# A recommender's attention kernel on Trainium2: from twelve 16-sample jobs to six 32-sample steps in the loop body

## The chip, the core and the metric

The kernel runs on one NeuronCore of one Trainium2 chip. The metric is the device time of one launch in microseconds (us), lower is better.

## The reference

Each of 2048 samples has 24 fields. A field's id picks a row of 128 values from an embedding table. Three attention layers with two heads of 64 follow, the softmax running over the 24 fields of one sample, and each layer adds its output to its input. The result is weighted by `final_w`. Beside it a small network (24*128 to 32, 32, 1) works on the embeddings.

```python
e = emb_table[ids]; att = e
for l in range(3):
    Q = (att @ Wq[l]).reshape(B, F, H, dh)
    K = (att @ Wk[l]).reshape(B, F, H, dh)
    V = (att @ Wv[l]).reshape(B, F, H, dh)
    scores = jnp.einsum('bfhd,bghd->bhfg', Q, K)
    probs = jax.nn.softmax(scores, axis=-1)
    out = jnp.einsum('bhfg,bghd->bfhd', probs, V).reshape(B, F, E)
    att = out + att
att_out = att.reshape(B, F * E) @ final_w
h = jax.nn.relu(e.reshape(B, F * E) @ W1 + b1)
h = jax.nn.relu(h @ W2 + b2)
return jax.nn.sigmoid(att_out + jax.nn.sigmoid(h @ W3 + b3))
```

All data is float32. Wq and Wk of a head are multiplied into one matrix M ahead of the loop, so a layer needs "keys" (M times the input, for each head) and "values" (Wv times the input).

## The kernel before, in words

The program is written engine by engine, with semaphores by hand: TensorE (PE), ScalarE (ACT), VectorE (DVE), GpSimd (POOL, the gathers) and SyncE (SP, loads and the store). Every engine walks the same list. An iteration takes 64 samples as `NS` = 4 sets of 16, and goes layer by layer: `JOBS` = 12 jobs of 16 samples, 32 iterations, of which the first and the last are written out and 30 are a loop.

The columns of a set are 16 samples of 24 fields, 384 in all. In `slot(i, c)` TensorE does, in this order: the output product of job c-3 (L317), the scores of job c-1 (L331), the keys of job c (L344) and its values (L357):

- **keys**: 384 columns in float32r, three passes (high part of M times high and low part of the input, low part of M times high part) for each of two heads, so 6 matmuls. ACT makes the high part (L507), DVE the low part (L655), ACT copies the result out (L563, L568).
- **values**: 4 matmuls of 128 columns, each for 4 samples padded to 32 rows. ACT copies them out (L517).
- **scores**: 16 matmuls, one a sample, 48 columns, on a quarter of the array's columns each.
- **softmax**: DVE maximum (L709) and subtraction (L718), ACT exponential (L547), DVE sum, reciprocal, product (L662, L667, L669) and a transpose in blocks of 32 (L682), which leaves `probsT`.
- **blocks**: ACT lays `probsT` into the zeroed, block-diagonal tile `blocks`, with one copy per quarter of the partitions (L537, four a job). One matmul of the output product then serves four samples.
- **output product**: 8 matmuls of 96 columns, on half of the array's columns each. DVE adds the layer's input (L701) into `attT`.

Jobs 8 to 11 are the last layer. It needs no output product: its values are one number a row (`mark_w`, L364), and DVE weighs the probabilities with them. What the residual adds to the result is weighed on DVE (L629, L636). In the same slots TensorE turns the next iteration's gathered rows (L303). The first product of the small network (L379) reads the columns of one field of all 64 samples straight out of `eT`, in which fields of a sample are neighbours, so that neighbouring columns are 32 elements apart. It is cut into three pieces of 8 matmuls, in slots 1 to 3.

A matmul on float32 operands is two records in the profile, on float32r or a transpose one.

## Time and profile before

| | before |
|---|---|
| median of 3 runs | 1320.8 us (1320.14 to 1321.12) |
| span of the profiled execution | 1318.9 us |
| PE busy | 1305.3 us (99%) |
| ACT busy | 1171.5 us (89%) |
| DVE busy | 1146.6 us (87%) |
| POOL busy | 396.3 us (30%) |

The span runs from the first to the last instruction of the profiled execution; the timed runs lie 1.9 us above it. Busy shares are averages over the span; matmuls are pipelined, so that a busy TensorE says that there was always one in flight, not that the array was full.

### The profile page before, as it was taken

To read this page: it belongs to the slowest core of one execution; us is meant where nothing else is said; L and a number is where in the kernel's file an instruction comes from. 1 tells how busy PE (TensorE), PEld (TensorE's weight loads), DVE (VectorE), ACT (ScalarE), POOL (GpSimd) and SP (SyncE) were. 2 spreads that over 40 slices of the span, in tenths; PEclk is the share of its full clock that TensorE was granted. 3 is DMA by queue.
4 is the path that set the end of the run, shared out by engine and by line. 5 is a ranking of instruction groups with operands and counts; after the bars stand their busy time and mean duration, and the time that the engine had idled before them with its cause. 6 is when DMAs were issued, how large, how long until landed. Compare 5 with 4: busy or idle time off the path is not lost.

```text
span 1318.9 us, 63693 instructions
## 1 busy us (share of the span) xinstructions
PE 1305.3 (99%) x24799; PEld 1120.1 (85%) x24799; DVE 1146.6 (87%) x3353; ACT 1171.5 (89%) x3122; POOL 396.3 (30%) x424
## 2 busy tenths in 40 slices
PE   7999999999999999999999999999999999999998
PEld 5888888888888888888888888888888888888886
DVE  4888888898888888888988888888889888888888
ACT  5899889998899998899988999988999889999887
POOL 6422333223333123332133332233321333322300
PEclk9999999999999999999999999999999999999999
DMA  3100000000000000000000000000000000000000
GB/s 80 33 15 16 24 24 24 14 12 22 24 24 19 13 16 24 24 24 14 12 22 24 24 20 12 16 24 24 24 14 12 22 24 24 20 12 16 24 2 3
DMA packets 18103, 26.94 MB, mean 20 GB/s; under 512 B 10240, under 2 KB 11928, under 8 KB 18076
## 3 DMA queue, kind: packets, MB, share of 16 engines
q0 software_dynamic: 12288, 25.19, 7.3%
q1 hardware_dynamic: 5788, 1.37, 0.5%
q8 instruction: 19, 0.31, 0.1%
q14 instruction: 8, 0.07, 0.0%
HBM read 26.53 MB, written 0.01 MB: 20 GB/s over the span
## 4 chain that ended last, share of the span: by engine, by line
PE 98%; DVE 1%; DMA 0%; SPq 0%; issue 0%; ACT 0%; ACTq 0%
PE keys_ps L344 36%; PE values_ps L357 17%; PE out_ps L317 16%; PE scores_ps L331 14%; PE dnn_ps L379 6%; PE turn_ps L303 5%; PE values_ps L364 4%; DMA b_sb<-in_L_rec_b_dram 0%; PE scores_ps L404 0%; PE out_ps L404 0%; PE dnn_ps L422 0%; PE dnn_ps L454 0%; PE turn_ps L447 0%; PE keys_ps L404 0%; DVE logit L826 0%
## 5 line engine op out<-in xcount | busy, mean ns | idle before, releaser
L278 POOL DMA_INDIRECT rows<-in_L_rec_emb_table_dram,ids_now x384 | 387.6, 1009 | 782.8 <-PE turn_ps L303 675.1
L537 ACT COPY blocks<-probsT 32x192 f32<-32x192 f32 x1024 | 357.7, 349 | 46.0 <-DVE probsT L682 37.1
L344 PE MATMUL keys_ps<-high,mT_high 128*128 128x384 f32 x768 | 299.6, 390 | 0.6 <-DVE low L655 0.6
L344 PE MATMUL keys_ps<-high,mT_low 128*128 128x384 f32 x768 | 259.1, 337 | 0.0
L344 PE MATMUL keys_ps<-low,mT_high 128*128 128x384 f32 x768 | 258.9, 337 | 0.0
L317 PE MATMUL out_ps<-blocks,values 128*64 128x96 f32 x4096 | 225.5, 252 | 0.0
L317 PEld LDWEIGHTS out_ps<-blocks,values 128*64 128x64 f32 x4096 | 177.4, 136 | 47.2 <-issue 30.9
L563 ACT COPY keys<-keys_ps 128x384 f32<-128x384 f32 x384 | 181.6, 473 | 12.7 <-PE keys_ps L344 2.4
L568 ACT COPY keys<-keys_ps 128x384 f32<-128x384 f32 x384 | 184.6, 481 | 4.2 <-PE keys_ps L344 0.5
L547 ACT ACTIVATE probs<-centred 128x192 f32<-128x192 f32 x384 | 140.1, 365 | 34.9 <-DVE centred L718 18.4
L517 ACT COPY values<-values_ps 128x512 f32<-128x512 f32 x256 | 153.3, 599 | 14.9 <-PE values_ps L357 14.8
L344 PEld LDWEIGHTS keys_ps<-high,mT_high 128*128 128x128 f32 x768 | 143.8, 187 | 25.7 <-DVE low L655 0.7
L709 DVE TENSOR_REDUCE row_max<-scores_ps 128x8 f32<-128x192 f32 x384 | 135.6, 353 | 32.5 <-PE scores_ps L331 30.5
L655 DVE TENSOR_TENSOR low<-attT,high 128x384 fp32r<-128x384 f32 x256 | 137.3, 536 | 10.4 <-ACT high L507 7.2
L344 PEld LDWEIGHTS keys_ps<-low,mT_high 128*128 128x128 f32 x768 | 145.1, 189 | 0.0
L344 PEld LDWEIGHTS keys_ps<-high,mT_low 128*128 128x128 f32 x768 | 144.5, 188 | 0.0
L718 DVE TENSOR_TENSOR centred<-scores_ps,row_max 128x192 f32<-128x192 f32 x384 | 136.0, 354 | 8.9
L331 PE MATMUL scores_ps<-keys,attT 128*32 128x48 f32 x8192 | 140.2, 209 | 0.2
L357 PE MATMUL values_ps<-wv_sb,eT 128*128 128x128 f32 x1024 | 135.6, 276 | 0.0
L357 PE MATMUL values_ps<-wv_sb,attT 128*128 128x128 f32 x1024 | 134.9, 275 | 0.0
L331 PEld LDWEIGHTS scores_ps<-keys,attT 128*32 128x32 f32 x8192 | 105.6, 109 | 34.3 <-issue 11.1
L357 PEld LDWEIGHTS values_ps<-wv_sb,eT 128*128 128x128 f32 x1024 | 133.0, 192 | 0.0
(110 smaller groups left out, 1839.8 us busy)
## 6 DMA issues: line engine op xcount, KB each, us to landing
rows<-in_L_rec_emb_table_dram,ids_now POOLq DMA_INDIRECT x384
w_sb<-in_L_rec_W_dram SPq DMA_DIRECT2D x1, 384.0 KB
x_int<-in_r_x_dram SPq DMA_DIRECT2D x1, 192.0 KB, 2.7
wq_sb<-in_L_rec_Wq_dram SPq DMA_DIRECT2D x1, 192.0 KB
wk_sb<-in_L_rec_Wk_dram SPq DMA_DIRECT2D x1, 192.0 KB
wv_sb<-in_L_rec_Wv_dram SPq DMA_DIRECT2D x1, 192.0 KB
cst<-consts_dram SPq DMA_DIRECT2D x1, 145.5 KB, 2.5
b_sb<-in_L_rec_b_dram SPq DMA_DIRECT2D x8, 0.1 KB
```

The source lines that it names most:

```text
L278: nc.gpsimd.indirect_dma_start(out=rows[:, s * GPS + k, :], out_offset=None, in_=emb_table, in_offset=bass.IndirectOffsetOnAxis(ap=ids_now ...
L317: last = nc.tensor.matmul(out_ps[h * DH:(h + 1) * DH, t * QB * F:(t + 1) * QB * F], values[:, b % 3, t, h * DH:(h + 1) * DH], blocks[:, b ...
L331: last = nc.tensor.matmul(scores_ps[q * Q:(q + 1) * Q, b % 2, t * H * F:(t + 1) * H * F].rearrange("p (h g) -> p h g", h=H), src[:, st, m, ...
L344: last = nc.tensor.matmul(keys_ps[:, h, 0:ROWS], m_part[:, lay, h, :], in_part[:, c % 2, :], start=(n == 0), stop=(n == len(passes) - 1))
L357: last = nc.tensor.matmul(values_ps[:, t, :], src[:, st, t * QB:(t + 1) * QB, :].rearrange("p b f -> p (b f)"), wv_sb[:, lay, :], start=Tr ...
L517: nc.scalar.copy(values[:, b % 3, :, :], values_ps[:, :, :]).then_inc(values_copied, 1)
L537: last = nc.scalar.copy(blocks[p, b % 3, :, q, :], probsT[p, b % 2, :, 0:F])
L547: nc.scalar.activation(probs[:, b % 2, :, 0:F], centred[:, b % 2, :, :], ACT.Exp).then_inc(exp_done, 1)
L563: nc.scalar.copy(keys[:, 0, :, :].rearrange("p b f -> p (b f)"), keys_ps[:, 0, 0:ROWS])
L568: nc.scalar.copy(keys[:, 1, :, :].rearrange("p b f -> p (b f)"), keys_ps[:, 1, 0:ROWS]).then_inc(keys_copied, 1)
L655: nc.vector.tensor_tensor(low[:, c % 2, :].rearrange("p (b f) -> p b f", b=SB), src[:, c % NS, :, 0:F], high[:, c % 2, :].rearrange("p (b ...
L718: nc.vector.tensor_tensor(centred[:, b, :, :], sc, row_max[:].unsqueeze(2).to_broadcast([P, T * H, F]), ALU.subtract).then_inc(centred_don ...
```

## The change

The iteration's work is regrouped. A step now takes 32 samples (`PS`), and the loop body has six steps (`NP`), for two 32-sample parts of each of three groups of 64: step k works on layer 2 - k%3, and layer l of a body belongs to the group l bodies back. So the order in a body is layer 2, 1, 0, 2, 1, 0. Bodies 0 to 2 and two draining ones (in which only the older layers have work) are written out, 29 are a loop.

- In a step TensorE does the output product of step k-3, the scores of step k-1, then keys of head 0, half of the values, keys of head 1, the other half, each over 32 samples. In a layer-2 step there is no output product: after the scores come the mark products, and the row transposes stand between the two heads' keys.
- `blocks` is laid by four DMAs from SP (`step` in the sync block) in place of ACT's four copies; a layer has one such tile, a row of it 32 wide instead of 24.
- The residual's weighing goes from DVE (L629, L636) to TensorE: 8 matmuls of 96 columns a step (`residual_ps`), whose result is one more group of columns in `marks`.
- The small network's product reads a copy, `e_fields`, in which the samples of a field are neighbours; ACT makes it (`copy_fields`, four copies a body). The product is one piece of 24 matmuls, right behind scores.
- `values_ps` is one bank for both halves of the values, the marks and the small network's product. `keys`, `centred`, `scores_ps` and `values` of a layer have one buffer.

The core of the diff:

```diff
-    T = SB // QB
-    NS = 4
-    ITB = NS * SB
-    NI = B // ITB
-    JOBS = L * NS
-    LAST = NI - 1
+    PS = 2 * SB
+    GS = 2 * PS
+    NI = B // GS
+    NP = 2 * L
...
+    JT = PS // QB
+    TV = JT // 2
+    G = H * JT
+    GM = G + JT
+    HALF = PS * F // 2
+    LASTL = L - 1
...
-        blocks = sb("blocks", [P, 3, T * H, QB, F])
+        inputs = [sb(f"input{lay}", [P, 2, PS, Q]) for lay in range(L)]
+        e_fields = sb("e_fields", [P, F, GS])
+        values = sb("values", [P, 2, JT, E])
+        blocks = [sb(f"blocks{lay}", [P, 2 if lay in HALVES else QB, G, Q]) for lay in range(LASTL)]
...
+        residual_ps = out_ps[:, :, HALF:HALF + JT // 2 * F]
+        dnn_ps = values_ps[:, 0:GS]
...
+        def at(k):
+            return LASTL - k % L, k // L
+        def back(i, k, d):
+            return i + (k - d) // NP, (k - d) % NP
...
+            def step(i, k):
+                i1, k1 = back(i, k, 1)
+                lay, p = at(k1)
+                if lay == LASTL or not there(i1, k1):
+                    return
+                i4, k4 = back(i1, k1, L)
+                if there(i4, k4):
+                    sp.wait_ge(out_done[lay], count(i4, k4))
+                    sp.sem_inc(blocks_free, 1)
+                sp.wait_ge(probs_turned[lay], count(i1, k1))
+                sp.sem_inc(blocks_free, 1)
+                for q in range(QB):
+                    r = slice(q * Q, (q + 1) * Q)
+                    at_block = q % 2 if lay in HALVES else q
+                    sp.dma_start(blocks[lay][r, at_block, :, :], probsT[r, lay, :, :]).then_inc(blocks_done[lay], 16)
...
+            def out_product(i, k):
+                lay, p = at(k)
+                pe.wait_ge(blocks_done[lay], count(i, k) * BLOCK_DMAS)
+                pe.wait_ge(values_copied[lay], count(i, k) * 2)
+                earlier = full_before(i, k)
+                if earlier:
+                    pe.wait_ge(att_done[at(earlier[1])[0]], count(*earlier))
...
+                for jt in range(JT):
...
+                        c, t = jt // TV, jt % TV
                         for h in range(H):
                             last = nc.tensor.matmul(
+                                out_ps[h * DH:(h + 1) * DH, c, t * QB * F:(t + 1) * QB * F],
+                                values[:, lay, jt, h * DH:(h + 1) * DH],
+                                blocks[lay][:, :, h * JT + jt, 0:F], start=True, stop=True)
+                last.then_inc(out_done[lay], 1)
...
+            def mark_products(i, k):
+                lay, p = at(k)
...
+                by_quad = inputs[lay][:, p, :, 0:F].rearrange("p (j q) f -> p q j f", q=QB)
+                for c in range(2):
+                    for q in range(QB):
                         last = nc.tensor.matmul(
+                            residual_ps[q * Q:(q + 1) * Q, c, :], mark_w[:, H, :],
+                            by_quad[:, q, c * (JT // 2):(c + 1) * (JT // 2), :], start=True, stop=True)
+                last.then_inc(marks_done, 1)
                 for h in range(H):
+                    for q in range(QB):
+                        last = nc.tensor.matmul(
+                            marks_ps[q * Q:(q + 1) * Q, h * JT * F:(h + 1) * JT * F], mark_w[:, h, :],
+                            by_quad[:, q, :, :], start=True, stop=True)
+                last.then_inc(marks_done, 1)
...
+            def dnn_product(i):
+                pe.wait_ge(fields_done, i * NSET + NSET)
+                earlier = full_before(i, NP - 1)
+                pe.wait_ge(values_copied[at(earlier[1])[0]], count(*earlier) * 2)
+                for m in range(FM):
+                    for q in range(QB):
+                        f = m * QB + q
+                        last = nc.tensor.matmul(dnn_ps[q * Q:(q + 1) * Q, :], w1_sb[:, f, :], e_fields[:, f, :],
+                                                start=(m == 0), stop=(m == FM - 1))
+                last.then_inc(dnn_done, 1)
...
+            def values_product(i, k, part):
+                lay, p = at(k)
+                if part:
+                    pe.wait_ge(values_copied[lay], count(i, k) * 2 - 1)
...
+                for jt in range(part * TV, (part + 1) * TV):
+                    last = nc.tensor.matmul(
+                        values_ps[:, (jt % TV) * E:(jt % TV + 1) * E],
+                        inputs[lay][:, p, jt * QB:(jt + 1) * QB, :].rearrange("p b f -> p (b f)"),
+                        wv_sb[:, lay, :], start=True, stop=True)
+                last.then_inc(values_done[lay], 1)
...
+            def step(i, k):
+                lay, p = at(k)
+                i1, k1 = back(i, k, 1)
+                i3, k3 = back(i, k, L)
+                if lay != LASTL and there(i3, k3):
+                    out_product(i3, k3)
+                if there(i1, k1):
+                    scores(i1, k1)
+                if lay == LASTL and there(i, k):
+                    mark_products(i, k)
+                if k == NP - 1 and there(i, k):
+                    dnn_product(i)
+                if there(i, k):
+                    pe.wait_ge(low_done[lay], count(i, k))
+                    keys_product(i, k, 0)
+                if turns(i, k):
+                    turn_rows(i, k)
+                if there(i, k):
+                    if lay != LASTL:
+                        values_product(i, k, 0)
+                    keys_product(i, k, 1)
+                    if lay != LASTL:
+                        values_product(i, k, 1)
...
+            def copy_fields(i, s):
+                act.wait_ge(e_copied, i * NSET + s + 1)
+                if not isinstance(i, int) or i:
                     act.wait_ge(dnn_done, i)
+                nc.scalar.copy(e_fields[:, :, s * SB:(s + 1) * SB],
+                               inputs[0][:, s // 2, s % 2 * SB:(s % 2 + 1) * SB, 0:F].rearrange(
+                                   "p b f -> p f b")).then_inc(fields_done, 1)
...
+            def step(i, k):
+                lay, p = at(k)
+                i1, k1 = back(i, k, 1)
+                i2, k2 = next_step(i, k)
+                if there(i1, k1) and at(k1)[0] != LASTL:
+                    copy_values(i1, k1, 1)
+                if there(i2, k2):
+                    high_part(i2, k2)
+                if lay == LASTL and there(i, k):
+                    copy_marks(i, k)
+                if k == NP - 1 and there(i, k):
                     act.wait_ge(dnn_done, i + 1)
+                    nc.scalar.copy(h1_part[:, bass.ds(i * GS, GS)], dnn_ps).then_inc(dnn_copied, 1)
+                if turns(*back(i, k, 1)):
+                    i0, k0 = back(i, k, 1)
+                    for s in turns(i0, k0):
+                        copy_fields(i0, s)
+                if there(i, k):
+                    copy_keys(i, k, 0)
+                for n, s in enumerate(turns(i, k)):
+                    copy_rows(i, s, n)
+                if there(i1, k1):
+                    exponentials(i1, k1)
+                if there(i, k):
+                    if lay != LASTL:
+                        copy_values(i, k, 0)
+                    copy_keys(i, k, 1)
...
-            def weigh_product(i, s):
-                dve.wait_ge(att_done, full_jobs(i, FULL - NS + s))
-                nc.vector.tensor_tensor(weighted[:, s % 2, :, :], attT[:, s, :, 0:F],
-                                        fwT[:].unsqueeze(1).to_broadcast([P, SB, F]),
-                                        ALU.mult).then_inc(weighted_done, 1)
...
+            def step(i, k):
+                i1, k1 = back(i, k, 1)
+                i2, k2 = next_step(i, k)
+                i3, k3 = back(i, k, L)
+                if there(i1, k1):
+                    centre(i1, k1)
+                if at(k3)[0] != LASTL and there(i3, k3):
+                    add_out(i3, k3)
+                if there(i2, k2):
+                    low_part(i2, k2)
+                if there(i1, k1):
+                    if at(k1)[0] == LASTL:
+                        add_marks(i1, k1)
+                    else:
+                        norm(i1, k1)
```

`HALVES` is empty and `PAGE_FILL` is 0, so neither has an effect.

TensorE's order, before: the loop's slot 8, with the output product of job 5, the scores of job 7, the keys of job 8 and, in the place of values, the last layer's marks.

```order
L317 MATMUL out_ps<-blocks,values 64x96 x8
L331 MATMUL scores_ps<-keys,attT 32x48 x16
L340 REGISTER_ALU
L344 MATMUL keys_ps<-high,mT_high 128x384
L344 MATMUL keys_ps<-low,mT_high 128x384
L344 MATMUL keys_ps<-high,mT_low 128x384
L344 MATMUL keys_ps<-high,mT_high 128x384
L344 MATMUL keys_ps<-low,mT_high 128x384
L344 MATMUL keys_ps<-high,mT_low 128x384
L364 MATMUL values_ps<-attT,mark_w 32x4x24 x8
```

TensorE's order, now: a full step of the loop (`inputs` of the layers take the place of `eT` and `attT`).

```order
L367 MATMUL out_ps<-blocks,values 64x96 x16
L381 MATMUL scores_ps<-keys,input 32x2x24 x32
L476 REGISTER_ALU
L425 MATMUL keys_ps<-high,mT_high 128x384 x2
L425 MATMUL keys_ps<-low,mT_high 128x384 x2
L425 MATMUL keys_ps<-high,mT_low 128x384 x2
L445 MATMUL values_ps<-wv_sb,input 128x128 x4
L425 MATMUL keys_ps<-high,mT_high 128x384 x2
L425 MATMUL keys_ps<-low,mT_high 128x384 x2
L425 MATMUL keys_ps<-high,mT_low 128x384 x2
L433 ISA
L445 MATMUL values_ps<-wv_sb,input 128x128 x4
```

Each kind has twice the matmuls in a row, and the values lie between and behind the keys of the two heads.

ACT's order, before: one full job of the loop.

```order
L517 COPY values<-values_ps 128x512
L532 REGISTER_ALU
L537 COPY blocks<-probsT 32x8x24 x4
L547 ACTIVATE probs<-centred 128x8x24
L507 CAST high<-attT 128x384
L562 REGISTER_ALU
L563 COPY keys<-keys_ps 128x384
L567 ISA
L568 COPY keys<-keys_ps 128x384
```

ACT's order, now: the end of a layer-2 step and the layer-1 step behind it, in the loop.

```order
L598 COPY input<-out_ps 128x16x24
L627 ACTIVATE probs<-centred 128x16x24
L615 COPY keys<-keys_ps 128x768
L582 CAST high<-input 128x768
L605 COPY e_fields<-input 128x24x16 x2
L611 ISA
L615 COPY keys<-keys_ps 128x768
L627 ACTIVATE probs<-centred 128x16x24
L591 COPY values<-values_ps 128x512
L615 COPY keys<-keys_ps 128x768
```

The copies into `blocks` are gone from ACT; in a layer-2 step the exponential stands behind the copies of the turned rows, in a full step ahead of the copy of the first half of the values. SP's loop has the DMAs into `blocks`, four behind each wait:

```order
L291 DMA blocks<-probsT 32x512 [waits probs_turned0]
L291 DMA blocks<-probsT 32x512 x3
L286 ISA [waits out_done1]
L291 DMA blocks<-probsT 32x512 [waits probs_turned1]
L291 DMA blocks<-probsT 32x512 x3
```

Each of the four a step is issued by SP alone, behind a wait for the transpose of that step.

## Rows read from the trace of the kernel before

**Rows 1.** The page: busy time by engine, and the last chain by line.

```profile
PE 1305.3 (99%) x24799; PEld 1120.1 (85%) x24799; DVE 1146.6 (87%) x3353; ACT 1171.5 (89%) x3122; POOL 396.3 (30%) x424
...
PE keys_ps L344 36%; PE values_ps L357 17%; PE out_ps L317 16%; PE scores_ps L331 14%; PE dnn_ps L379 6%; PE turn_ps L303 5%; PE values_ps L364 4%; DMA b_sb<-in_L_rec_b_dram 0%; PE scores_ps L404 0%; PE out_ps L404 0%; PE dnn_ps L422 0%; PE dnn_ps L454 0%; PE turn_ps L447 0%; PE keys_ps L404 0%; DVE logit L826 0%
```

**Rows 2.** Timeline of PE over one job: start us, us, instruction, count.

```profile
602.47 0.55 PE L331 MATMUL scores_ps<-keys,attT 128*32 128x48 f32 x32
602.94 0.44 PE L344 MATMUL keys_ps<-high,mT_high 128*128 128x384 f32 x1
603.22 0.34 PE L344 MATMUL keys_ps<-low,mT_high 128*128 128x384 f32 x1
...
603.91 0.34 PE L344 MATMUL keys_ps<-high,mT_low 128*128 128x384 f32 x1
604.09 1.05 PE L357 MATMUL values_ps<-wv_sb,attT 128*128 128x128 f32 x8
605.08 0.88 PE L317 MATMUL out_ps<-blocks,values 128*64 128x96 f32 x16
605.89 0.55 PE L331 MATMUL scores_ps<-keys,attT 128*32 128x48 f32 x32
```

**Rows 3.** Timelines of PE over some ns: the records then in flight, first one's start.

```profile
604.65 0.50 PE L357 MATMUL values_ps<-wv_sb,attT 128*128 128x128 f32 x3
...
605.21 0.42 PE L317 MATMUL out_ps<-blocks,values 128*64 128x96 f32 x6
...
605.70 0.25 PE L317 MATMUL out_ps<-blocks,values 128*64 128x96 f32 x2
...
605.95 0.40 PE L331 MATMUL scores_ps<-keys,attT 128*32 128x48 f32 x20
...
606.21 0.23 PE L331 MATMUL scores_ps<-keys,attT 128*32 128x48 f32 x4
```

**Rows 4.** The chain in order of time, 613 to 656 us: start, us, what.

```profile
614.51 0.47 PE values_ps L364 x16
614.98 0.48 PE turn_ps L303 x3
...
630.33 0.80 PE dnn_ps L379 x11
631.12 0.34 PE scores_ps L331 x31
...
655.28 0.48 PE turn_ps L303 x3
```

**Rows 5.** Groups by line: busy us, mean ns of one, idle before.

```profile
L537 ACT COPY blocks<-probsT 32x192 f32<-32x192 f32 x1024 | 357.7, 349 | 46.0 <-DVE probsT L682 37.1
...
L568 ACT COPY keys<-keys_ps 128x384 f32<-128x384 f32 x384 | 184.6, 481 | 4.2 <-PE keys_ps L344 0.5
...
L517 ACT COPY values<-values_ps 128x512 f32<-128x512 f32 x256 | 153.3, 599 | 14.9 <-PE values_ps L357 14.8
...
L709 DVE TENSOR_REDUCE row_max<-scores_ps 128x8 f32<-128x192 f32 x384 | 135.6, 353 | 32.5 <-PE scores_ps L331 30.5
L655 DVE TENSOR_TENSOR low<-attT,high 128x384 fp32r<-128x384 f32 x256 | 137.3, 536 | 10.4 <-ACT high L507 7.2
...
L682 DVE STREAM_TRANSPOSE probsT<-probs 128x256 f32<-128x256 f32 x256 | 113.7, 444 | 7.8
```

**Rows 6.** DMAs: a load's us to landing, SP's issues, its last wait.

```profile
x_int<-in_r_x_dram SPq DMA_DIRECT2D x1, 192.0 KB, 2.7
...
9.62 0.42 SPq L253 DMA_DIRECT2D b_sb<-in_L_rec_b_dram  x1
10.08 0.42 SPq L254 DMA_DIRECT2D b_sb<-in_L_rec_b_dram  x1
...
SPq L81 <- DMA out_dram<-y: 1.2, 1, 1.2
```

**Rows 7.** Timeline of PE at the start: the first keys product.

```profile
17.15 0.69 PE L344 MATMUL keys_ps<-high,mT_high 128*128 128x384 f32 x1
```

More of the change, by code:

```diff
@@ new lines, in keys_product @@
+            def keys_product(i, k, h):
+                lay, p = at(k)
+                for n, (m_part, in_part) in enumerate(((mT_high, high), (mT_high, low), (mT_low, high))):
+                    for c in range(2):
+                        last = nc.tensor.matmul(keys_ps[:, h, c, 0:HALF], m_part[:, lay, h, :],
+                                                in_part[:, k % 2, c * HALF:(c + 1) * HALF],
+                                                start=(n == 0), stop=(n == 2))
+                last.then_inc(keys_done[lay], 1)
@@ L386, in _ @@
+            for _ in range(PAGE_FILL):
+                pe.sem_inc(aligned, 1)
             pe.wait_ge(cst_loaded, 16)
@@ new lines, in _ @@
+            with act.Fori(3, NI) as i:
+                for k in range(NP):
+                    step(i, k)
+            for i in range(NI, NI + LASTL):
+                for k in range(NP):
+                    step(i, k)
+                    if i == NI + LASTL - 1 and k == 4:
+                        act.wait_ge(tail_pe, 1)
+                        act.wait_ge(tail_loaded, N_TAIL_LOADED)
+                        nc.scalar.activation(h1[:], out_ps[:, 0, :], ACT.Relu, bias=b1_sb[:]).then_inc(h1_done, 1)
```

823 lines of the change are left out of this document (360 added, 463 removed).

## The prediction

> **What bounds the kernel now.** I read the page first: PE is busy 99% of the span, and the last chain runs through PE alone, nearly all of it in products [rows 1]. So only what changes TensorE's own time, or makes it wait, moves the end. The chain in order of time then gives the iteration: the row transposes of one slot start at 614.98 and come again at 655.28 [rows 4], so 64 samples cost 40.30 us. 32 of these are 1289.6; 29.3 of the span lie around them.
>
> Then I took one job apart, since a group's time is not the sum of its matmuls. Records come in rounds (four at once on quarters of the array's columns, two on halves, one on all), and the pitch of a round is read between two starts. Scores: (606.21 - 605.95)/6 = 0.043 us a round of four [rows 3]. Output: (605.70 - 605.21)/6 = 0.082 a round of two [rows 3]. Values: (604.65 - 604.09)/5 = 0.112 a record [rows 2, 3]. Keys: (603.91 - 603.22)/4 = 0.173 [rows 2]. From start to start the groups take scores 0.47, keys 1.15, values 0.99, output 0.81 [rows 2]. Less 8, 6, 8 and 8 rounds there remain 0.13, 0.11, 0.09 and 0.155: **a fixed 0.48 us a job at the changes of kind**, whatever the number of matmuls. It stands where the width of the array's parts changes; keys to values, both on the whole array, costs nothing (604.09 - 603.91 is one keys pitch).
>
> **The change on TensorE.** I rebuild a body of six steps from these prices.
> - A full step: output 16*0.082 + 0.155 = 1.47; scores 16*0.0426 + 0.13 = 0.82 (0.0426 is the pitch at more digits); keys 12*0.173 + 0.11 = 2.19; values 16*0.112 + 0.09 = 1.88. Together 6.36, where two jobs cost 6.84. Values to keys, inside the step, has no row; it lies between 0 (keys to values) and 0.1 (keys behind scores: the first takes 603.22 - 602.94 = 0.28 instead of 0.17 [rows 2]). I take 0, being nearer: same width.
> - A layer-2 step: scores 0.68; residual products 4 rounds of 96 columns, 0.33; marks 4 rounds of 192 columns, 0.65 (0.16 a round, from the pitches at 48 and 96 columns); the change to keys 0.14; keys 2.19; six transposes at 0.109 (3*0.109 + 0.15 = 0.48 now [rows 4]), 0.65; the change to the next output 0.09. Together 4.73. Marks now show the same: 4*0.082 + 0.14 = 0.47 [rows 4].
> - The small network's product. One piece takes 0.80, and 0.80 + 0.34 - 0.48 = 0.66 where scores follow [rows 4]; with a third like the first, 2.25 an iteration. At 64 columns a round should be 0.056 (between 0.043 at 48 and 0.082 at 96); it is 0.15 to 0.17, which I put down to its columns lying 32 elements apart. From `e_fields`, behind scores of the same width: 12*0.056 = 0.67. Bounds: 0.67, and 2.0 if the stride is not the cause.
>
> The body is 4*6.36 + 2*4.73 + 0.67 = **35.6**, against 40.30. Of the 4.7 gained, 3.8 are changes of kind (6.4 to 2.7), 1.6 the small network, and 0.7 is given for the residual. The DVE work that this replaces was hidden.
>
> **The other engines.** ACT and DVE durations go up by about 0.9 ns a column: 384 columns cost ACT 0.48 and DVE 0.54, 192 cost DVE 0.35 [rows 5]; 768 are then 0.83 and 0.90. ACT's `blocks` copies (357.7 us [rows 5]) go; four field copies of about 0.5 (up to 1.4 with a stride penalty like TensorE's) and longer row copies come. A body is 6 high parts and 12 keys copies of 0.83, 8 values copies of 0.60, 6 exponentials of 0.55, marks 0.8 twice, rows and fields 3.9: about 29 us. DVE: 6 times 1.08 (maximum, subtraction), 4 additions and 6 low parts of 0.90, 4 times 2.1 for sum, reciprocal, product and transpose, twice 2.4 for marks, 28.7. Both under 35.6, so neither is the bound by load. What matters is order, which I follow step by step (us from a step's start):
> - The second half of the values waits for ACT's copy of the first half. Keys copy, exponential, values copy end about 2.1 behind the last keys record of head 0; TensorE gets there at 0.17 + 0.89 + 1.04 = 2.11. Just in time: 0 to 0.1 a full step.
> - Scores of a layer-2 step wait for ACT's keys copy, 0.34 + 0.83 against 1.16 of values ahead of them: 0.07, twice.
> - **The blocks.** In a layer-2 step the exponential stands behind copies of keys and rows and ends at 5.3; DVE's 2.1 bring `probsT` at 7.4. SP issues four DMAs 0.46 apart (10.08 - 9.62 [rows 6]), so the last starts at 8.85. Its time to land has no row: a 192 KB load takes 2.7, the 8 KB store 1.2 after its issue of 0.4 [rows 6], so 1.6 to 2.7; I take 2.3, nearer the load for its size. That is 11.2, and the output product that needs them starts two steps on, at 4.73 + 6.36 + 0.1 = 11.2. The product from the step ahead of the other layer-2 step comes out equal (7.4 + 3.7 against 6.36 + 4.73 + 0.1). So the margin is zero, twice a body for each wait chain; at 2.7 each costs 0.4. If one output waits, the next chain gains the same time.
>
> The Trainium skill (DMA: Bandwidth & Descriptors, Anatomy of one DMA) puts a fixed 2.0 us on any DMA, plus bytes over 436 GB/s, which speaks against moving short copies to DMAs. By it 64 KB land in 2.15, the blocks at 11.0, and no output product waits.
>
> I add 0.5 a body for the waits: **36.1**.
>
> **Start and end.** Bodies 0, 1, 32 and 33 lack layers, so their chains lie open. One layer alone is about 16: high and low 1.7, keys and values 4.1, scores 0.8, softmax 3.7, DMAs 3.7, output and addition 2.4. The first keys start at 17.15 now [rows 7]; with six rows transposed and every M made first, about 20. I lay the steps out with these durations: body 0 (14 us of work, one chain open) ends at 42, body 1 (27.5 of work, outputs late by 2 to 3 twice) at 74.5. Then 30 full bodies, 1083. Body 32 takes 28, body 33 with the last marks and the tail 28.5. Products behind idle stretches start slow (0.69 against 0.44 for a first keys record [rows 2, 7]): 4 in all. Sum 74.5 + 1083 + 56.5 + 4 = 1218, and 1.9 for what lies around the span of the run shown: **1220 us**.
>
> **Rivals.**
> - *Blocks late* (0.12): the outputs wait longer than the zero margin bears, as with 1 us more (gathers on the same DMA engines, or slow landing). Two waits of 1 us in 30 bodies: +60, 1280. For: no row shows a DMA between tiles. Against: SP has nothing else to issue, and the one load shown with its landing, three times as large, takes 2.7.
> - *Slower than before* (0.05): the same mechanism decides against the change from 100/(2*30) = 1.7 us on, that is when the last DMA takes 4.0 from its issue. At 4.5, 1350. Against it stands the 2.7 of the load [rows 6].
> - *ACT's order* (0.12): single buffers (`values_ps`, `keys`, `centred`) make TensorE wait 0.3 in each step: 6*0.3*30 = 54 more, 1270. For: margins under 0.1 in every full step. Against: ACT idles a fifth of a body and catches up.
> - *The small network's product stays slow, or values to keys costs* (0.08): +1.4 and +0.4 a body, 1235 to 1275.
> - *Code is fetched again at the loop's branch* (0.03): now the loop's 30 branches leave PE 99% busy [rows 1]. A fetch of one DMA's 2.7 a body would give 29*2.7 = 78 more, 1298. TensorE's loop has the same number of matmuls as now. The Trainium skill (Runtime: NRT & Kernel Launch, Instruction fetch mechanics) says that a taken branch whose target has left the instruction memory forces such a fetch; by 2048 instructions for PE, both bodies stay inside.
>
> **How the numbers follow.** The forecast has 0.60: 1199 (no waits) to 1245 (the DMAs at 2.7). The rivals share the rest. The range 1198 to 1272 leaves out the late blocks' upper half, the fetch and the slower case, and something below. A difference of 0.2%, 2.6 us, is about what a measurement of this kernel can tell from none. Faster 0.92, same 0.01, slower 0.07 (that rival's 0.05, and 0.02 out of the other waits, where they come out several times as long).
>
> **What would show it.** Right: in the profile after, a period of 35.6 to 36.6 us between like transposes; scores from start to start 0.82 and output 1.47; the small network's product under 0.8 in one piece; L367 waiting for DMAs under 0.3 each; ACT near 80%. Wrong: gaps ahead of L367 of 1 us, ahead of the second L445 of 0.3, or a first round behind values as slow as behind scores.

## The result and the profile after the change

| | before | after |
|---|---|---|
| median of the runs | 1320.6 us (1320.1 to 1321.1, 4 runs) | 1263.4 us (1261.7 to 1267.7, 4 runs) |
| span of the profiled execution | 1318.9 us | 1260.3 us |
| period of the loop | 40.30 us | 37.04 us |

The ratio is 0.957, with a 95% interval of 0.955 to 0.959. The change is faster, as forecast, and the time lies in the range (1198 to 1272), but 43 us above the 1220 predicted: 57 were gained where 100 were expected. The question is where the 43 went.

The page after, with the rows that answer to [rows 1] and [rows 5]:

```profile
PE 1198.9 (95%) x24799; PEld 1083.5 (86%) x24799; DVE 896.6 (71%) x1565; ACT 875.5 (69%) x1459; POOL 377.1 (30%) x424
...
L445 PEld LDWEIGHTS values_ps<-wv_sb,input 128*128 128x128 f32 x2048 | 257.4, 192 | 21.4 <-ACT values L591 21.4
...
L367 PE MATMUL out_ps<-blocks,values 128*64 128x96 f32 x4096 | 200.0, 250 | 34.5 <-DMA blocks<-probsT 33.2
```

TensorE is still the engine that ends last, but it is no longer always busy, and two of its waits have names. Output products wait for the DMAs into `blocks`: 33.2 us in all, more than half of it before 160 us and 8 in the draining bodies; in the bodies between it is 0.2 to 0.3 each. Second halves of the values wait for ACT's copy of the first half: 21.4, counted at the weight load (PEld), of which TensorE's products lose about 0.1 each time.

TensorE's timeline over one full step, which answers to [rows 2, 3] (start us, us, instruction, count):

```profile
613.06 1.54 PE L367 MATMUL out_ps<-blocks,values 128*64 128x96 f32 x32
614.53 0.89 PE L381 MATMUL scores_ps<-keys,input 128*32 128x48 f32 x64
615.35 0.61 PE L425 MATMUL keys_ps<-high,mT_high 128*128 128x384 f32 x2
...
616.49 1.05 PE L445 MATMUL values_ps<-wv_sb,input 128*128 128x128 f32 x8
...
618.45 1.16 PE L445 MATMUL values_ps<-wv_sb,input 128*128 128x128 f32 x8
619.53 0.89 PE L381 MATMUL scores_ps<-keys,input 128*32 128x48 f32 x64
```

From start to start: output 1.47 and scores 0.82, as forecast. A second half of the values (618.45 to 619.53) takes 1.08 where its matmuls need 0.98 (the second record starts 0.21 behind the first, not 0.11). One body, by its busy times, and then three rows of the chain in order of time inside it, which answer to [rows 4]:

```profile
601.29:638.33 37.04, 36.75 (x773) 33.36 (x772) 27.69 (x49) 27.07 (x45) 11.57 (x13) 1.00 0.19 50
```
```profile
604.64 0.66 PE out_ps L460 x6
...
624.47 0.22 issue
624.68 1.54 PE out_ps L367 x32
...
633.53 0.68 PE values_ps L417 x48
```

The body reaches from the scores of one layer-2 step to the like ones 37.04 later; its row gives the stretch, its length, busy us of PE, weight load, DVE, ACT and POOL, then the granted clock, 1.00 (2.4 GHz), the DMA engines' busy share and GB/s. The small network's product is 0.68, as forecast. (From start to start it is 0.79, with 0.71 for the scores ahead of it: together the same 1.50 as 0.82 and 0.68.)

What TensorE would need with no wait is read where there is none. A layer-2 step's scores end with the start of the residual products, which wait for ACT's copy of the values. In the kernel with the values' copy ahead of the exponential (below) one such group has no wait:

```profile
627.32 0.89 PE L381 MATMUL scores_ps<-keys,input 128*32 128x48 f32 x64
628.04 0.54 PE L399 MATMUL out_ps<-input,mark_w 128*32 128x96 f32 x16
```

It takes 0.72. In the body above the two take 0.92 (601.29 to 602.21) and 0.80. So the body splits, by the starts of its groups, into 35.8 of products (forecast 35.6) and **1.28 of waits**: 0.43 at four second halves of the values, 0.40 ahead of the two output products that follow the transposes (the DMAs have 0.22 of it, at 624.68), 0.28 ahead of the residual products, and 0.17 of slow rounds inside the scores group at 607.86, at no semaphore.

### The profile page after: what moved, and what is told of

The parts are those of the page before. It is cut to its first block, busy times and chain, and to the rows that moved or that the text cites. A ratio compares the mean times of both kernels' runs of the same rounds, so it can differ in the third digit from the quotient of the medians.

```text
span 1260.3 us, 58004 instructions
## 1 busy us (share of the span) xinstructions
PE 1198.9 (95%) x24799; PEld 1083.5 (86%) x24799; DVE 896.6 (71%) x1565; ACT 875.5 (69%) x1459; POOL 377.1 (30%) x424
## 4 chain that ended last, share of the span: by engine, by line
PE 90%; DVE 3%; DMA 2%; SPq 2%; issue 2%; ACT 1%; ACTq 0%; DVEq 0%
PE keys_ps L425 33%; PE values_ps L445 18%; PE out_ps L367 15%; PE scores_ps L381 12%; PE values_ps L405 3%; PE out_ps L460 3%; PE out_ps L399 2%; DMA blocks<-probsT 2%; SPq L291 2%; PE values_ps L417 2%; DVE probsT L758 1%; DVE probs L751 0%; DVE row_sum L747 0%; DMA b_sb<-in_L_rec_b_dram 0%; DVE low L739 0%
## 5 line engine op out<-in xcount | busy, mean ns | idle before, releaser
L615 ACT COPY keys<-keys_ps 128x768 f32<-128x768 f32 x384 | 307.8, 801 | 237.7 <-PE keys_ps L425 236.1
L445 PE MATMUL values_ps<-wv_sb,input 128*128 128x128 f32 x2048 | 283.7, 282 | 0.0
L445 PEld LDWEIGHTS values_ps<-wv_sb,input 128*128 128x128 f32 x2048 | 257.4, 192 | 21.4 <-ACT values L591 21.4
L367 PE MATMUL out_ps<-blocks,values 128*64 128x96 f32 x4096 | 200.0, 250 | 34.5 <-DMA blocks<-probsT 33.2
L367 PEld LDWEIGHTS out_ps<-blocks,values 128*64 128x64 f32 x4096 | 178.4, 138 | 61.1 <-issue 54.1
L709 DVE TENSOR_REDUCE row_max<-scores_ps 128x16 f32<-128x384 f32 x192 | 107.1, 558 | 142.0 <-PE scores_ps L381 141.9
L739 DVE TENSOR_TENSOR low<-input,high 128x768 fp32r<-128x768 f32 x192 | 182.0, 948 | 3.4 <-ACT high L582 3.4
L381 PE MATMUL scores_ps<-keys,input 128*32 128x48 f32 x12288 | 176.2, 208 | 0.0
L381 PEld LDWEIGHTS scores_ps<-keys,input 128*32 128x32 f32 x12288 | 149.8, 110 | 24.0 <-ACT keys L615 1.2
L591 ACT COPY values<-values_ps 128x512 f32<-128x512 f32 x256 | 149.2, 583 | 27.7 <-PE values_ps L445 27.3
L582 ACT CAST high<-input 128x768 fp32r<-128x768 f32 x192 | 162.2, 845 | 0.7 <-DVE input L730 0.7
L425 PEld LDWEIGHTS keys_ps<-high,mT_high 128*128 128x128 f32 x768 | 116.7, 191 | 35.6 <-issue 19.2
L730 DVE TENSOR_TENSOR input<-out_ps,input 128x768 f32<-128x768 f32 x128 | 121.3, 948 | 8.1 <-PE out_ps L367 6.4
L714 DVE TENSOR_TENSOR centred<-scores_ps,row_max 128x384 f32<-128x384 f32 x192 | 107.0, 558 | 6.7
```

The costliest lines, as they stand in the source:

```text
L367: last = nc.tensor.matmul(out_ps[h * DH:(h + 1) * DH, c, t * QB * F:(t + 1) * QB * F], values[:, lay, jt, h * DH:(h + 1) * DH], blocks[lay ...
L381: last = nc.tensor.matmul(scores_ps[q * Q:(q + 1) * Q, 0:G * F].rearrange("p (h j g) -> p h j g", h=H, j=JT)[:, :, jt, :], inputs[lay][:, ...
L425: last = nc.tensor.matmul(keys_ps[:, h, c, 0:HALF], m_part[:, lay, h, :], in_part[:, k % 2, c * HALF:(c + 1) * HALF], start=(n == 0), stop ...
L445: last = nc.tensor.matmul(values_ps[:, (jt % TV) * E:(jt % TV + 1) * E], inputs[lay][:, p, jt * QB:(jt + 1) * QB, :].rearrange("p b f -> p ...
L582: nc.scalar.copy(high[:, k % 2, :].rearrange("p (b f) -> p b f", b=PS), inputs[lay][:, p, :, 0:F]).then_inc(high_done[lay], 1)
L591: nc.scalar.copy(values[:, lay, part * TV:(part + 1) * TV, :].rearrange("p t e -> p (t e)"), values_ps[:, :]).then_inc(values_copied[lay], 1)
```

## The experiments

Each has its edit, what was expected, what was measured. Times are medians; the changed kernel has 1263.4, the kernel before 1320.6 in all of them.

### One more change of kind: output and scores in two pieces

```diff
-                    out_product(i3, k3)
-                if there(i1, k1):
-                    scores(i1, k1)
+                    out_half(i3, k3, 0)
+                    scores(i1, k1, 0)
+                    out_half(i3, k3, 1)
+                    scores(i1, k1, 1)
```

> The changed kernel with the output product and the scores of a full step each cut in two and laid alternately: half the output product, half the scores, half, half. The same matmuls, one more change to output and one more to scores in each of four full steps a body. Theory (a fixed price at each change of kind, 0.155 for output and 0.13 for scores, read before the change): +0.285 a full step, 1.14 a body, 35 in all, 1298; waits do not grow, since half an output product covers the keys copy. Rival (what was read as a fixed price was a wait or a refill that these neighbours hide): 1263 to 1270.

1304.5 us, +41, ratio to before 0.987 (0.985 to 0.989).

```profile
594.20 0.88 PE L361 MATMUL out_ps<-blocks,values 128*64 128x96 f32 x16
595.01 0.55 PE L377 MATMUL scores_ps<-keys,input 128*32 128x48 f32 x32
595.49 0.88 PE L361 MATMUL out_ps<-blocks,values 128*64 128x96 f32 x16
596.30 0.55 PE L377 MATMUL scores_ps<-keys,input 128*32 128x48 f32 x32
596.78 0.44 PE L422 MATMUL keys_ps<-high,mT_high 128*128 128x384 f32 x1
```

594.20 to 596.78 is 2.58, against 1.47 + 0.82 = 2.29 in one piece: +0.29 for the same matmuls. The loop's period is 38.24, +1.20, of which 4*0.287 = 1.15 are these. The whole kernel loses 41 where the theory had 35. The fixed price at a change of kind is real and as large as read beforehand.

### The small network's access, in both kernels

```diff
-                        last = nc.tensor.matmul(dnn_ps[q * Q:(q + 1) * Q, :], w1_sb[:, f, :], e_fields[:, f, :],
+                        last = nc.tensor.matmul(dnn_ps[q * Q:(q + 1) * Q, :], w1_sb[:, f, :], inputs[0][:, :, :, f],
```

> The changed kernel without e_fields: the small network's product reads the fields straight from the layer-0 input, neighbouring columns 32 elements apart, still as one piece of 24 matmuls, and ACT makes no field copies. Theory (the stride is the cause of 0.17 a round): that product takes 2.0 to 2.25 instead of 0.80, ACT loses some 2.2 of load, which is not the bound: +1.2 to +1.45 a body, 1302 to 1310. Rival (it was slow before because it was cut into three pieces of eight among other kinds): the product stays near 0.8 and the time at 1255 to 1264.

1308.3 us, +45, as the theory had it. From start to start the product takes 621.63 - 619.46 = 2.17 instead of 0.79:

```profile
619.46 2.24 PE L417 MATMUL values_ps<-input,w_sb 128*32 128x64 f32 x48
621.63 0.62 PE L425 MATMUL keys_ps<-high,mT_high 128*128 128x384 f32 x2
```

The same in the kernel before:

```diff
-                                eT[:, :, :, f], start=(m == 0), stop=(m == FM - 1))
+                                eT[:].rearrange("p s b q -> p (s b q)")[:, f * ITB:(f + 1) * ITB], ...)
```

> The kernel before, with one access changed: the small network's product reads 64 neighbouring columns of eT in place of 64 columns 32 elements apart. It leaves out the right choice of elements (the small network gets wrong inputs); number, shape and place of all matmuls stay. Theory (the stride alone costs 0.10 a round): 24 rounds by 0.10 less, 0.7 from the pieces' 2.25 to 0.8 plus what changes of kind hold, -1.4 to -1.6 an iteration: 1270 to 1277. Rival (the product is slow because it stands in three pieces): 1316 to 1321.

1303.8 us, ratio 0.988 (0.986 to 0.989): only 17 gained, less than the theory and more than the rival had. An iteration takes 39.80 instead of 40.30.

```profile
621.48 0.43 PE L379 MATMUL dnn_ps<-eT,w_sb 128*32 128x64 f32 x16
621.73 0.52 PE L331 MATMUL scores_ps<-keys,eT 128*32 128x48 f32 x32
...
631.91 0.88 PE L317 MATMUL out_ps<-blocks,values 128*64 128x96 f32 x16
633.12 0.55 PE L331 MATMUL scores_ps<-keys,attT 128*32 128x48 f32 x32 [0.33 <-ACT keys L568]
633.90 0.44 PE L344 MATMUL keys_ps<-high,mT_high 128*128 128x384 f32 x1 [0.23 <-DVE low L655]
```

The pieces fall as they should, the first to 621.73 - 621.48 = 0.25 from 0.66, all three from 2.24 to 0.97. But 0.7 is given back at once, in two waits that the kernel before did not have. In this iteration ACT is busy 36.35 of 39.80 us. So the kernel before, with PE at 99%, was only about half a us an iteration away from waiting for its other engines. That cheaper products alone would not have brought the 57 us, and ACT had to be freed of `blocks` as well, is argued from this and from the next two runs; no run has the regrouping of the matmuls alone.

### Blocks laid by ACT, and half by ACT

```diff
+            def copy_blocks(i, k):            # called behind high_part, for the job two steps back
+                act.wait_ge(probs_turned[lay], count(i, k))
...
+                for q in range(QB):           # second kernel: range(2, QB), SP keeps q = 0 and 1
+                    nc.scalar.copy(blocks[lay][r, q, :, 0:F], probsT[r, lay, :, 0:F])
```

> The changed kernel with blocks laid by four ACT copies a step, as before the change, in place of SP's four DMAs; a copy is 32x384, ACT makes them in the next step behind the high part. ACT gains about 2.0 a full step, 8 a body, and stands at 34 to 35 of 37. Theory one (laying by DMA freed ACT, and that was needed): ACT becomes the bound or its order makes TensorE wait 0.5 a step, 39.5 to 41 a body, 1340 to 1385. Theory two (the DMAs' issue and landing, 4.1 from transpose to landing, cost as much as they free): copies are there 1 to 2 earlier, the waits of 33 for blocks go, and the time is 1240 to 1275.

> The changed kernel with blocks laid half and half: SP issues two DMAs a step, ACT copies the other two quarters of the partitions in the next step, behind the high part, where it stood idle for about 1.5. Theory (four issues of 0.6 in a row are what makes the blocks late): the last DMA starts 1.2 earlier, and blocks are whole 1.2 earlier; the waits for blocks (33 in all, most in the first four bodies) fall to about 12, the other waits (values, marks) stay: 1235 to 1250. Rival (ACT's added 4 a body make TensorE wait elsewhere as much): 1260 to 1275.

All by ACT: 1521.8 us, ratio 1.152 (1.150 to 1.154). Half: 1353.7, ratio 1.025 (1.023 to 1.026). Both far worse than any of the cases I had named. ACT of the second kernel (half the copies), in the step behind the transposes, and what TensorE then waits for:

```profile
612.11 1.04 ACT L640 COPY blocks<-probsT 32x384 f32<-32x384 f32 x2 [1.01 <-DVE probsT L772]
613.17 1.72 ACT L606 COPY e_fields<-input 128x384 f32<-128x384 f32 x2
614.78 0.80 ACT L616 COPY keys<-keys_ps 128x768 f32<-128x768 f32 x1
615.47 0.53 ACT L628 ACTIVATE probs<-centred 128x384 f32<-128x384 f32 x1
615.90 0.58 ACT L592 COPY values<-values_ps 128x512 f32<-128x512 f32 x1
```
```profile
616.53 1.16 PE L446 MATMUL values_ps<-wv_sb,input 128*128 128x128 f32 x8 [1.57 <-ACT values L592]
```

The copies themselves are 1.04; the wait ahead of them, 1.01, costs as much, since field, keys and values copies stand behind it. I had taken ACT's idle time in this step for free, and the field copies were to use it. With all four copies that wait of TensorE is 2.4, twice a body, and what follows it runs at a lower clock (two stretches of the first kernel, the wait and what came behind it; columns as above):

```profile
620.50:622.87 2.37, 0.01 (x1) 0.00 (x0) 0.48 (x2) 2.37 (x6) 0.92 (x1) 1.00 0.19 55
622.87:626.70 3.83, 3.83 (x40) 3.50 (x40) 1.70 (x5) 1.96 (x3) 0.61 (x1) 0.63 0.00 0
```

So the DMAs into `blocks` belong to the change: with the copies on ACT, at the place tried, the regrouping is 15% slower than before. Another place in ACT's order was not tried. ACT is not the bound by load (33.2 busy of 45.1); its order is.

### Eight DMAs in place of four

```diff
-                    sp.dma_start(blocks[lay][r, at_block, :, :], probsT[r, lay, :, :])
+                    for g in range(2):        # gs: the groups of one head
+                        sp.dma_start(blocks[lay][r, at_block, gs, :], probsT[r, lay, gs, :])
```

> The changed kernel with each of the four DMAs into blocks cut in two (the two heads apart): the same bytes, eight issues of SP a step instead of four. Theory (SP's issues come one after another at 0.6 each whatever their size, and the four waits for blocks have no margin): the last DMA of a step starts 2.4 later, output products wait by about that twice a body, 4.5 to 4.8 a body, 1400 to 1410. Rival one (the issue goes by bytes, 0.3 each): 1263 to 1268. Rival two (there is slack of 1 us or more behind the waits seen): 1300 to 1340.

1497.6 us, ratio 1.134 (1.131 to 1.137), +234. An issue on SP takes 0.63 from start to start whether it moves 64 or 32 KB, so rival one falls, and so does rival two. The output product waits by what I worked out, but the time is 90 above the theory's, for what comes then:

```profile
631.81 2.57 PE L369 MATMUL out_ps<-blocks,values 128*64 128x96 f32 x32 [2.53 <-DMA blocks<-probsT]
634.30 1.44 PE L383 MATMUL scores_ps<-keys,input 128*32 128x48 f32 x64
```
```profile
629.28:631.81 2.53, 0.00 (x1) 0.03 (x1) 1.98 (x4) 2.53 (x5) 1.92 (x3) 1.00 0.32 89
631.81:635.60 3.79, 3.79 (x96) 3.57 (x96) 0.09 (x1) 0.70 (x1) 2.88 (x4) 0.55 0.31 84
```

Behind 2.53 us without work the granted clock is 0.55 (nearly all of the stretch at 1.2 GHz), and output and scores take 3.8 instead of 2.29. A wait of 2.5 costs 4.0 here; twice a body that is 8.0, less the 0.4 that the changed kernel waits there already, 7.6 against 7.2 a body measured. In the kernel with half the copies on ACT, the clock behind the wait of 1.57 stayed at 1.00.

### Values ahead of the exponential

```diff
+                if there(i, k) and lay != LASTL:
+                    copy_values(i, k, 0)
                 if there(i1, k1):
                     exponentials(i1, k1)
                 if there(i, k):
-                    if lay != LASTL:
-                        copy_values(i, k, 0)
                     copy_keys(i, k, 1)
```

> The changed kernel with one order turned round: in a full step ACT copies the first half of the values ahead of the exponential, not behind it. The changed kernel takes 1263.4, 37.04 a body in the steady part. Theory (ACT's order makes TensorE wait): the gap between the last keys record of head 1 and the next values record falls from 0.31 to the 0.19 that stands before output products with no wait, four times a body; 0.4 to 0.5 a body, 14 over 31 bodies, 1249. Rival (the output products are held by the DMAs into blocks, whose margin is zero, so any time won there is given back): the exponential comes 0.2 to 0.6 later, the blocks too, and the waits ahead of L367 grow by as much as the values' waits shrink: 1260 to 1272.

1276.8 us, +13, ratio 0.967 (0.965 to 0.968), 37.55 a body. The theory fell. The rival's mechanism held, at a price 5 us above its range:

```profile
L445 PEld LDWEIGHTS values_ps<-wv_sb,input 128*128 128x128 f32 x2048 | 265.8, 192 | 0.2 <-ACT values L591 0.2
L367 PE MATMUL out_ps<-blocks,values 128*64 128x96 f32 x4096 | 201.5, 252 | 67.3 <-DMA blocks<-probsT 67.2
```

The waits for values go from 21.4 to 0.2, and those for `blocks` from 33.2 to 67.2; what is added stands in the steady bodies (0.7 twice a body). ACT's order in the changed kernel is a trade between two chains that both end at TensorE.

### The residual back on DVE

```diff
+                if at(k)[0] == LASTL and there(i, k):
+                    weigh(i, k)      # behind norm: product with fwT, then the sum over fields; residual_ps is gone
```

> The changed kernel with the residual's weighing back on DVE (a product with fwT and a sum along the fields, 768 columns each, in a layer-2 step, and one product with ones at the end): TensorE loses 8 matmuls of 96 columns a layer-2 step, ACT one copy. Theory (TensorE's time bounds the body): -0.33 to -0.35 twice a body, and the wait ahead of the marks partly stays: -0.5 to -0.7 a body, 1242 to 1250. Rival (the loop goes at the pace of the chain from scores over softmax and DMAs to the output product, and DVE's 1.9 more behind each norm sits in it): 1263 to 1290.

1305.8 us, +42, ratio 0.988 (0.987 to 0.990), 38.55 a body, although TensorE has 0.67 a body less to do. DVE, and ACT's exponential behind it:

```profile
608.74 0.92 DVE L773 TENSOR_TENSOR weighted<-input,fwT 128x768 f32<-128x768 f32 x1
609.80 0.95 DVE L777 TENSOR_REDUCE att_part<-weighted 128x768 f32 x1
610.67 0.55 DVE L702 TENSOR_REDUCE row_max<-scores_ps 128x16 f32<-128x384 f32 x1
```
```profile
611.84 0.53 ACT L623 ACTIVATE probs<-centred 128x384 f32<-128x384 f32 x1 [0.63 <-DVE centred L707]
```
```profile
612.89 1.16 PE L440 MATMUL values_ps<-wv_sb,input 128*128 128x128 f32 x8 [0.58 <-ACT values L587]
```

Maximum and exponential come 1.9 late, the values copy stands behind them, and a second half of the values waits 0.6, twice a body. The rival had the late chain right, but not its price (1263 to 1290). That it was the place and not the load is argued from DVE's busy share of 75%; another place was not tried.

### The exponential first, and what stopped TensorE

Three kernels, each built on the one ahead of it. The exponential ahead of head 0's keys copy; then also the values ahead of it in full steps; then also the row copies ahead of it in layer-2 steps, with the values' wait moved behind the residual products.

```diff
+                if there(i1, k1):
+                    exponentials(i1, k1)
                 if there(i, k):
                     copy_keys(i, k, 0)
                 for n, s in enumerate(turns(i, k)):
                     copy_rows(i, s, n)
-                if there(i1, k1):
-                    exponentials(i1, k1)
```

> The changed kernel with one order turned round on ACT: the exponential stands ahead of the copy of head 0's keys, in a full step (0.7 to 0.8 earlier) and in a layer-2 step (1.6 to 2.2 earlier, ahead of the row copies too, in a gap where ACT idled 0.7). One start-up wait is added. Theory (the chain from scores over exponential, norm, transpose and DMAs to the output product is exactly as long as TensorE's two steps, so that what shortens it takes away the waits for blocks): the steady part's 0.2 to 0.4 a body of such waits and the 3 to 5 of bodies 2 and 3 go, the waits for values (0.1, four a body) and marks stay: 36.6 to 36.8 a body, 1244 to 1252. Rival (the waits behind the transposes are for ACT's row copies, and the DMAs' chain does not bind): 1258 to 1264.

> As the one before, and in a full step ACT copies the first half of the values ahead of head 0's keys: exponential, values, keys, keys. Theory: the values copy alone ahead of the exponential cost 13 because the exponential came later; here it doesn't, so the 0.1 to 0.12 of each second half of the values is won, four a body, 0.45 a body by 31: 14 below the kernel with the exponential first, 1230 to 1238. Rival (what is won at the values goes to a wait for blocks again, or the keys copies come too late for the scores): no better than the kernel with the exponential first.

> As the one before, and in a layer-2 step ACT copies the turned rows ahead of both keys copies, and TensorE waits for the last values copy only ahead of the mark products, not ahead of the residual products. Theory: the output product behind the transposes no longer waits for the row copies (0.19 to 0.37 twice a body), and the scores group of a layer-2 step gives back 0.13: 35.8 to 36.1 a body, against 35.6 of products and 0.17 of slow rounds in one scores group; 10 to 15 below the one before, 1216 to 1226. Rival (blocks are late again once the rest is out of the way): within 4 of the one before.

1334.1 us (ratio 1.010, 1.008 to 1.011), 1303.2 (0.987, 0.986 to 0.989) and 1296.4 (0.983, 0.981 to 0.984). None of the six cases named came out. The second and third steps gain 31 and 7, but the first loses 71. All engines, in the step behind the transposes of the first of them:

```profile
600.87 0.97 POOL L322 DMA_INDIRECT rows<-in_L_rec_emb_table_dram,ids_now  x1 [11.16 <-PE out_ps L462]
...
601.88 2.41 SPq L291 DMA_DIRECT2D blocks<-probsT  x4
...
602.95 1.01 PE L383 MATMUL scores_ps<-keys,input 128*32 128x48 f32 x53
...
604.28 0.37 PE L383 MATMUL scores_ps<-keys,input 128*32 128x48 f32 x11 [0.32 <-issue]
```
```profile
605.50 0.56 DVE L711 TENSOR_REDUCE row_max<-scores_ps 128x16 f32<-128x384 f32 x1 [3.72 <-PE scores_ps L383]
```
```profile
602.95:604.59 1.64, 1.32 (x67) 1.00 (x65) 0.00 (x0) 1.60 (x3) 1.09 (x2) 1.00 0.48 140
610.99:611.81 0.82, 0.82 (x66) 0.75 (x64) 0.00 (x0) 0.00 (x0) 0.00 (x0) 1.00 0.00 0
```

The scores group takes 1.64 instead of 0.82. It stops in its middle for 0.5 with a further 0.2 ahead of that, with all its operands there ("issue": no semaphore), at the full clock of 1.00. DVE sees the result 1.05 us after the last record's start, where every undisturbed group shows 0.27. This happens twice a body (between 300 and 1100 us all 40 such groups take 1.5 to 1.9), always in the step in which POOL gathers and, as the exponential is earlier now, SP's four DMAs run at the same time; the 16 DMA engines then move 140 GB/s. In the changed kernel, where the DMAs of this step start after its scores, the same group has only the 0.17 of slow rounds, and DVE sees it 0.49 behind its last record. The gathers alone can do that much: with `blocks` laid by ACT, so with no DMA into them at all, the group takes 0.96 (616.29 to 617.25). What else ran there were ACT's field copies; without them (the kernel with the strided access) the 0.15 was still there. So the last kernel moves the gathers alone:

```diff
                         pool.wait_ge(rows_turned, (i - 1) * NSET + s + 1)
+                        if s % 2 == 0:
+                            pool.wait_ge(high_done[0], (i - 1) * 2 + s // 2 + 1)
```

> The kernel with the three orders of ACT turned round (1296.4), and POOL's gathers held back: a burst of six waits for the high part of the layer-0 job, so it starts about 2.3 later, and its first rows land behind the scores of the step that follows the transposes. In the kernels with the exponential first those scores stop inside the group for 0.8 to 1.1, twice a body, at no semaphore, while both the gathers and the DMAs into blocks run; with the gathers alone there it is 0.15 in the changed kernel. Theory (the two kinds of transfers together are what stops TensorE there): the stop goes, 1.7 to 2.0 a body, 36.4 to 36.8 a body, 1236 to 1246. Rival (the DMAs into blocks alone do it, or ACT's field copies, which stay where they are): 1290 to 1300. Third (the gathers stop another scores group instead, as they now run into the next step's): 1250 to 1296, with a slow group one step on.

1270.9 us, ratio 0.963 (0.961 to 0.964), 37.46 a body: 25.5 of the expected 50 to 60. The scores that stopped are clean:

```profile
612.20 1.85 SPq L291 DMA_DIRECT2D blocks<-probsT  x3
...
612.61 0.89 PE L385 MATMUL scores_ps<-keys,input 128*32 128x48 f32 x64
...
613.56 0.56 DVE L712 TENSOR_REDUCE row_max<-scores_ps 128x16 f32<-128x384 f32 x1 [2.02 <-PE scores_ps L385]
613.66 0.97 POOL L324 DMA_INDIRECT rows<-in_L_rec_emb_table_dram,ids_now  x1 [10.14 <-ACT high L586]
```

SP's DMAs alone (80 GB/s in this stretch) do not disturb them, and ACT's field copies, at their old place, don't either; that the gathers take part is shown. Part of it moved, as the third case said. In the body's second half the gathers begin at 631.38, right as the scores end and with SP's DMAs landing. Their records stay clean, but DVE sees the result 1.55 after the last one's start; one step on, scores and the small network's product take 0.3 longer. What is held up inside the chip (reads of operands, or of instructions) no run separates; I leave it open. No version beat the changed kernel.

## Why the prediction came out as it did

- **What bounds the kernel before.** TensorE, as its 99% said. But the prediction did not ask how near its waits were: with 1.27 less of TensorE's time an iteration, the kernel before gained 0.50 and waited for the rest.
- **Changes of kind** at 0.48 a job: right, shown by the trace (1.47, 0.82) and by cutting two groups (+0.287 against 0.285 worked out). Values to keys at 0 was right.
- **The small network's product**: right, 0.68 against 0.67, and the stride is what made it slow, in both kernels. The Trainium skill (SBUF — State Buffer, Door 1: The DMA port swizzle) says that accesses to one 16-byte line go at full rate and each new line pays, so that fp32 can be strided freely up to four elements. By that rule 32 elements apart must be slow and neighbours fast; the traces agree, with 2.17 against 0.79 for the same 24 matmuls. No run has a stride between.
- **Products of a body**: 35.6 forecast, 35.8 measured; 6 us over 30 bodies.
- **The step that failed is the size of the waits**: "I add 0.5 a body for the waits". They are 1.28 in the steady part, 23 us over 30 bodies, and bodies 2 and 3 take 39.1 and 39.9 instead of 37.0, another 5. Two of the mechanisms were named. ACT's copy of the first half cost 0.10 to 0.13 in each full step where I wrote 0 to 0.1. The blocks' margin is zero or less: the fourth issue on SP starts 1.82 behind the first (620.64, 622.46), where 0.46 apart, taken from loads, gives 1.38; from the exponential's end to the transposed probabilities pass 2.6 and not 2.1 (617.92 to 620.55), as the low part stands between. From the last issue to the output product pass 2.2 (622.46 to 624.68), and the page of the kernel with the values ahead of the exponential, which has the same DMAs, gives 2.0 from issue to landing; I had taken 2.3. The Trainium skill (DMA: Bandwidth & Descriptors, Anatomy of one DMA) gives its 2.0 us plus bytes over 436 GB/s for the path from GpSimd, and these are SP's; the 2.15 estimated from it is near both measured values. That then "no output product waits" did not follow, since the issues were late, not the landing.
- Two of the waits I had not named: residual products behind the values copy (0.28), and slow rounds at no semaphore (0.17).
- Two slips of the sum: 7.4 and three issues of 0.46 are 8.78, not 8.85, and without the 0.5 a body the forecast is 1205, not 1199. Neither matters here.
- **Other engines**: forecast 29 for ACT and 28.7 for DVE a body, measured 27.1 and 27.7. That neither bounds by load was right, and it does not say much: with half the copies, a wait of 1.0 and 1.0 of copies in ACT's queue cost TensorE 1.6.
- **Start and end**: body 2 starts at 78.0 (forecast 74.5), since the first output products wait up to 7.7 for DMAs; the two draining bodies and the tail take 65.7 instead of 60.5, with output products that wait 3.4 and 3.7. Together 9. So the 43 are 6 of products, 23 of steady waits, 5 of bodies 2 and 3, and 9 of start and end: all on one side, none made good by another, and the range held with 9 to spare.
- **Its own signs**: the period, 37.04, lies outside the 35.6 to 36.6 that would have shown it right, and ACT is busy 73% of a body, not near 80%. Scores, output and the small network's product came out as said, and the steady waits ahead of L367 stay under 0.3 but for one of 0.7.
- **The late blocks' price**, 2 us a body for each us: right for the waits (2.5 each, twice a body), too small for the time, since a wait that long also costs clock. The kernel would have become slower than before not at 1.7 us of lateness but earlier: the gain was 57 and not 100, which two waits of 57/(2*30) = 0.95 a body use up. **No second code fetch** at the branch: the trace shows no instruction packets in the loop's steady bodies, and no gap there.

## What to carry to other kernels

Read the price of a change between kinds of matmul from start-to-start times, and cost a regrouping with it; that part of the forecast held to 1% here. When a change makes the bounding engine's work cheaper, work out each chain that comes back to it (here scores, exponential, norm, transpose, DMAs, output product) with the issue time of every DMA in it, because the gain ends where the first of them has no slack, and an order that shortens one chain lengthens another. Idle time in an in-order queue is not free for a task that has to wait for something.

## What the runs showed of the hardware

- A DMA of 32 partitions takes SP 0.63 us to issue at 64 KB and at 32 KB alike; its landing shows 2.0 us after the issue, and the output product that waits for it starts 2.2 after the issue's start.
- Waits of TensorE of 2.4 to 2.5 us were followed by a granted clock of 0.55 to 0.65 over the next 3.8 us, one of 1.6 by 1.00.
- Matmuls of 48 columns can stop at full clock and with no semaphore while gathers and short DMAs land together: 0.8 us of TensorE and a further 0.8 until the reader sees the result (with the gathers later, 1.3 of the second, and in most groups nothing of the first). In the same traffic (0.45 of the DMA engines' time, 116 GB/s, 609 to 613 us of the changed kernel) keys and values groups keep their pace.
